# Last layer: second product with tokens on partitions, statistics by batch-norm instructions, transposes back

**Profile.** How to read it: one execution, slowest core, us unless ns; L and a number is a source line. 1 busy time by engine, 2 the same in 40 slices (tenths; PEclk the granted TensorE clock), 3 DMA queues, 4 the chain that set the end, 5 groups by cost and what they waited for, 6 DMA issues and landing times. The chain is left out here.

```text
span 957.2 us, 22122 instructions
## 1 busy us (share of the span) xinstructions
PE 870.9 (91%) x9122; PEld 657.5 (69%) x9146; DVE 696.7 (73%) x797; ACT 507.5 (53%) x705; POOL 457.4 (48%) x303
## 2 busy tenths in 40 slices
PE   4889999999999977778999999999999988999994
PEld 3656666666666635656778877778778867878882
DVE  6576696876968975987887888878887654565457
ACT  4434343443445435667667776668675652544432
POOL 1351231221313532757777678776775572443240
PEclk9989999999999999789999999999999999999997
DMA  9413333233243335000000000000000007655621
GB/s 306 139 40 110 107 113 123 100 111 111 93 130 101 122 112 178 14 14 13 13 13 8 8 14 13 14 12 2 13 14 13 13 2 171 144 140 140 154 67 66
DMA packets 59788, 73.47 MB, mean 77 GB/s; under 512 B 20720, under 2 KB 45296, under 8 KB 59120
## 3 DMA queue, kind: packets, MB, share of 16 engines
q1 hardware_dynamic: 59696, 72.15, 26.8%
HBM read 46.57 MB, written 21.36 MB: 71 GB/s over the span
## 5 line engine op out<-in xcount | busy, mean ns | idle before, releaser
L389 PE MATMUL bank<-norm_hi,ff_hi 128*128 128x512 f32 x256 | 109.4, 427 | 13.8 <-DVE f_h L1454 12.2
L889 ACT ACTIVATE g<-bank 128x512 f32<-128x512 f32 x64 | 38.3, 599 | 153.0 <-PE bank L391 152.9
L390 PE MATMUL bank<-norm_lo,ff_hi 128*128 128x512 f32 x256 | 100.2, 391 | 0.0
L391 PE MATMUL bank<-norm_hi,ff_lo 128*128 128x512 f32 x256 | 100.2, 391 | 0.0
L1230 DVE TENSOR_TENSOR h<-bank,g 128x512 f32<-128x512 f32 x64 | 44.2, 690 | 76.1 <-PE bank L391 75.7
L758 POOL TENSOR_TENSOR pT_lo<-pr,pT_hi 128x1024 bf16<-128x1024 f32 x32 | 80.0, 2506 | 28.3 <-ACT pT_hi L998 28.3
L391 PE MATMUL bank<-norm_hi,k_lo 128*128 128x512 f32 (+1 forms) x256 | 87.9, 343 | 0.0
L1459 DVE TENSOR_TENSOR f_lo<-f_h,f_hi 128x512 fp32r<-128x512 f32 x64 | 71.4, 1116 | 12.5 <-ACT f_hi L1022 12.5
L1454 DVE TENSOR_TENSOR f_h<-bank,f_g 128x512 f32<-128x512 f32 x64 | 43.8, 685 | 50.1 <-PE bank L391 44.5
L389 PEld LDWEIGHTS bank<-norm_hi,ff_hi 128*128 128x128 f32 x256 | 48.2, 188 | 30.3 <-DVE f_h L1454 17.4
L389 PE MATMUL bank<-norm_hi,k_hi 128*128 128x512 f32 x128 | 62.4, 487 | 4.8 <-DVE up_lo L401 2.4
(11 more groups left out here) (231 smaller groups left out, 2628.4 us busy)
## 6 DMA issues: line engine op xcount, KB each, us to landing
raw_a<-in_genW SPq DMA_DIRECT2D x64, 256.0 KB
generated<-raw_b SPq DMA_DIRECT2D x32, 512.0 KB, 3.0
wd<-generated SPq DMA_DIRECT2D x16, 512.0 KB, 5.3
wu<-generated SPq DMA_DIRECT2D x16, 512.0 KB, 7.0
x<-in_xT SPq DMA_DIRECT2D x8, 512.0 KB, 12.9
vB<-vT SPq DMA_DIRECT2D x64, 64.0 KB
out_T<-o SPq DMA_DIRECT2D x16, 256.0 KB, 2.3
raw_a<-in_upT SPq DMA_DIRECT2D x4, 512.0 KB, 7.3
```

Of the source, the lines that this page charges most:

```text
L389: nc.tensor.matmul(out_, w_hi, hi, start=start, stop=False)
L390: nc.tensor.matmul(out_, w_hi, lo, start=False, stop=False)
L391: return nc.tensor.matmul(out_, w_lo, hi, start=False, stop=stop)
L889: nc.scalar.activation(g[:, m % 2], bank[2 * (m % 2)][:], ACT.Gelu).then_inc(g_ready, 1)
```

**Old kernel.**

- median of 3 runs: 958.03 us (957.42 to 962.67)
- the profiled execution's own time: 958.75 us
- span of its profile: 957.2 us
- granted TensorE clock, mean of the span: 0.978
- TensorE matmul busy: 870.9 us (91%)
- VectorE busy: 696.7 us (73%)
- ScalarE busy: 507.5 us (53%)
- GpSimd busy: 457.4 us (48%)

**Reference program.**

```python
# L2: B = 64, L = 64, D = 256, BN = 128
Wd_b = Wd + dWd                       # (B, BN, D)
Wu_b = Wu + dWu                       # (B, D, BN)
down = relu(einsum('bld,bnd->bln', x, Wd_b) + bd)
up = einsum('bln,bdn->bld', down, Wu_b) + bu
x = x + up
# L3
mean = jnp.mean(x, axis=-1, keepdims=True)
var = jnp.mean(jnp.square(x - mean), axis=-1, keepdims=True)
out = (x - mean) * rsqrt(var + 1e-5) * weight + bias
out = (out + tanh(cond @ lin_w.T + lin_b)[:, None, :]) * weight + bias
```

**Patch.** The up product of a chunk now puts tokens on partitions: `narrow` (64 tokens of a batch) is the weight, the batch's `wu` the moving operand with 256 columns, and two batches share the 128 partitions of a bank's part. ScalarE first writes `x` plus the bias `bu` to `xb`, and products of `xb` with an identity matrix put that into the same banks ahead of the up product, which accumulates onto it. VectorE then takes mean and variance of each token along the free axis with `bn_stats` and `bn_aggr`, makes the newton step on 128 x 4 tiles and normalises into `zn`; TensorE transposes `zn` back, and VectorE applies weight and shift from those banks. The products for mean and variance, the tiles `z`, `zs`, `zc`, `zsq`, and GpSimd's part in the last layer go.

```diff
-                        def square_last(c):
-
-                            act.wait_ge(zc_ready, c + 1)
+                        def widen(c):
+
+                            act.wait_ge(f_done, c * 4 + 4)
                             if c > 0:
-                                act.wait_ge(var_ready, c)
-                            nc.scalar.activation(zsq[:], zc[:, c % 2], ACT.Square).then_inc(zsq_ready, 1)
+                                act.wait_ge(ident_ready, c)
+                            for t in range(HALVES):
+                                nc.scalar.activation(xb[:, t], x[:, t, span(c, T)], ACT.Identity, bias=vec[:, BU, t:t + 1]).then_inc(xb_ready, 1)
 
                         def root_last(c):
 
-                            act.wait_ge(var_ready, c + 1)
+                            act.wait_ge(var_ready, c * 4 + 4)
                             if c > 0:
-                                act.wait_ge(l_newton, c * 4)
-                            nc.scalar.activation(l_mse[:], bank[7], ACT.Identity, bias=eps5[:, 1:2], scale=0.5).then_inc(l_root, 1)
-                            act.wait_ge(l_root, c * 3 + 1)
-                            nc.scalar.activation(l_y0[:], l_mse[:], ACT.Abs_reciprocal_sqrt, scale=2.0).then_inc(l_root, 1)
-                            act.wait_ge(l_root, c * 3 + 2)
-                            nc.scalar.activation(l_y15[:], l_y0[:], ACT.Copy, scale=1.5).then_inc(l_root, 1)
+                                act.wait_ge(l_newton, c * 5)
+                            nc.scalar.activation(l_y0[:], l_mv[:, :, 1], ACT.Abs_reciprocal_sqrt, bias=eps5[:, 0:1]).then_inc(l_root, 1)
...
-                        def widen(c):
-
-                            for t in range(HALVES):
-                                dve.wait_ge(up_ready, c * 2 + t + 1)
-                                if t == 0 and c > 0:
-                                    dve.wait_ge(zc_ready, c)
-                                nc.vector.scalar_tensor_tensor(out=z[:, t], in0=bank[4 + t], scalar=vec[:, BU, t:t + 1],
-                                                               in1=x[:, t, span(c, T)], op0=ALU.add, op1=ALU.add).then_inc(z_ready, 1)
-                            dve.wait_ge(z_ready, c * 2 + 2)
+                        def statistics(c):
+
+                            for i in range(4):
+                                dve.wait_ge(up_ready, c * 4 + i // 2 * 2 + 2)
+                                nc.vector.bn_stats(l_stats[:, i], bank[4 + i // 2][:, i % 2 * D:(i % 2 + 1) * D]).then_inc(stats_ready, 1)
+                            for i in range(4):
+                                dve.wait_ge(stats_ready, c * 4 + i + 1)
+                                nc.vector.bn_aggr(l_mv[:, i], l_stats[:, i]).then_inc(var_ready, 1)
+
+                        def newton_last(c):
+
+                            dve.wait_ge(var_ready, c * 4 + 4)
+                            nc.vector.tensor_scalar(l_half[:], l_mv[:, :, 1], 1e-5, 0.5, ALU.add, ALU.mult).then_inc(l_newton, 1)
+                            dve.wait_ge(l_newton, c * 5 + 1)
+                            dve.wait_ge(l_root, c + 1)
+                            nc.vector.tensor_tensor(l_a[:], l_half[:], l_y0[:], ALU.mult).then_inc(l_newton, 1)
+                            dve.wait_ge(l_newton, c * 5 + 2)
+                            nc.vector.tensor_tensor(l_a[:], l_a[:], l_y0[:], ALU.mult).then_inc(l_newton, 1)
+                            dve.wait_ge(l_newton, c * 5 + 3)
+                            nc.vector.tensor_scalar(l_a[:], l_a[:], -1.0, 1.5, ALU.mult, ALU.add).then_inc(l_newton, 1)
+                            dve.wait_ge(l_newton, c * 5 + 4)
+                            nc.vector.tensor_tensor(l_r[:], l_a[:], l_y0[:], ALU.mult).then_inc(l_newton, 1)
+
+                        def normalize_last(c):
+
+                            dve.wait_ge(l_newton, c * 5 + 5)
                             if c > 0:
-                                dve.wait_ge(mean_ready, c)
-                            nc.vector.tensor_tensor(zs[:], z[:, 0], z[:, 1], ALU.add).then_inc(zs_ready, 1)
-
-                        def center(c):
-
-                            dve.wait_ge(mean_ready, c + 1)
-                            if c >= 2:
-                                dve.wait_ge(out_ready, c * 2 - 2)
-                            nc.vector.tensor_tensor(zc[:, c % 2], z[:], over_second(bank[6], HALVES), ALU.subtract).then_inc(zc_ready, 1)
+                                dve.wait_ge(turned_ready, c * 4)
+                            for i in range(4):
+                                nc.vector.tensor_scalar(zn[:, i], bank[4 + i // 2][:, i % 2 * D:(i % 2 + 1) * D], l_mv[:, i, 0:1], l_r[:, i:i + 1],
+                                                        ALU.subtract, ALU.mult).then_inc(zn_ready, 1)
 
                         def finish_last(c):
 
-                            dve.wait_ge(l_newton, c * 4 + 4)
-                            dve.wait_ge(zsq_ready, c + 1)
-                            nc.vector.tensor_tensor(zc[:, c % 2], zc[:, c % 2], over_second(l_nt[:], HALVES), ALU.mult).then_inc(zr_ready, 1)
-                            dve.wait_ge(zr_ready, c + 1)
+                            dve.wait_ge(turned_ready, c * 4 + 4)
                             if c >= 2:
                                 dve.wait_ge(sent[c % 2], c // 2 * 32)
                             for t in range(HALVES):
                                 nc.vector.scalar_tensor_tensor(
                                     out=o[:, c % 2, t].rearrange("p (b k) -> p b k", b=CB),
-                                    in0=zc[:, c % 2, t].rearrange("p (b k) -> p b k", b=CB), scalar=w2[:, t:t + 1],
+                                    in0=bank[6 + t].rearrange("p (b k) -> p b k", b=CB), scalar=w2[:, t:t + 1],
                                     in1=over_tokens(cv[:, SHIFT3, t, span(c, CB)]), op0=ALU.mult, op1=ALU.add).then_inc(out_ready, 1)
...
-                        def up_last(c):
-
-                            pe.wait_ge(wu_ready[c % 2], (c // 2 + 1) * 32)
-                            pe.wait_ge(relu_ready, c + 1)
+                        def widen(c):
+
+                            pe.wait_ge(xb_ready, c * 2 + 2)
                             if c == 0:
                                 pe.wait_ge(sexp, UNITS * 2)
                             else:
-                                pe.wait_ge(z_ready, c * 2)
-                            for t in range(HALVES):
-                                for b in range(CB):
-                                    mm = nc.tensor.matmul(bank[4 + t][:, span(b, L)], wu[c % 2][:, b, t * P:(t + 1) * P], narrow[:, span(b, L)],
-                                                          start=True, stop=True)
-                                mm.then_inc(up_ready, 1)
-
-                        def mean_last(c):
-
-                            pe.wait_ge(zs_ready, c + 1)
+                                pe.wait_ge(zn_ready, c * 4)
+                            for i in range(4):
+                                for t in range(HALVES):
+                                    at = slice(i % 2 * D + t * P, i % 2 * D + (t + 1) * P)
+                                    mm = nc.tensor.matmul(bank[4 + i // 2][:, at], xb[:, t, span(i, P)], ident[:],
+                                                          start=(i % 2 == 0 and t == 0), stop=False, skip_group_check=True)
+                            mm.then_inc(ident_ready, 1)
+
+                        def up_last(c):
+
+                            pe.wait_ge(wu_ready[c % 2], (c // 2 + 1) * 32)
+                            pe.wait_ge(relu_ready, c + 1)
+                            for b in range(CB):
+                                i, e = b // 2, b % 2
+                                mm = nc.tensor.matmul(bank[4 + i // 2][e * L:(e + 1) * L, i % 2 * D:(i % 2 + 1) * D], narrow[:, span(b, L)], wu[c % 2][:, b],
+                                                      start=False, stop=True, skip_group_check=True, tile_position=(0, e * L))
+                                if e == 1:
+                                    mm.then_inc(up_ready, 1)
+
+                        def turn_back(c):
+
                             if c > 0:
-                                pe.wait_ge(zc_ready, c)
-                            nc.tensor.matmul(bank[6], mean1[:], zs[:], start=True, stop=True).then_inc(mean_ready, 1)
-
-                        def variance_last(c):
-
-                            pe.wait_ge(zsq_ready, c + 1)
-                            if c > 0:
-                                pe.wait_ge(l_root, c * 3 - 2)
-                            for k in range(HALVES):
-                                mm = nc.tensor.matmul(bank[7], mean1[:], zsq[:, k], start=(k == 0), stop=(k == 1))
-                            mm.then_inc(var_ready, 1)
+                                pe.wait_ge(out_ready, c * 2)
+                            for i in range(4):
```

(131 more changed lines are left out.)

**Estimate beforehand.** TensorE was taken to pace the closing stretch until 940 us, with a lone chunk's chain in the tail behind; -8 us in the tail, -2 of waits and +1 to +6 of TensorE's work, from 958, gave about 952 us, range 942 to 962.

**After the run.** Change in run time: -1.7%.

The kernel takes 943.66 us (median of 4 runs, 942.3 to 944.6) against 959.04 us for the kernel before in the runs that it was compared with: a ratio of 0.9832, 95% interval 0.9807 to 0.9857, 15.4 us less. The profiled execution took 943.7 us, with a span of 942.2 us.

A forecast was written before the change was run, and what follows sets the result against it.

The forecast's parts named there:

- The up product: TensorE's work per chunk: half the matmuls with 256 moving columns, 16 records in 3.4 us against 3.52 us, no gain.
- Identity products and transposes: TensorE's work per chunk: eight identity products as 16 records, 1.8 to 2.6 us; eight transposes add 1.1 us.
- The feared full cost of each weight load: Unfavourable case on TensorE: every identity product pays its weight load in full, entering the sum as +6 us.
- predicted loss of 0.2 to 1.0 us: TensorE's work per chunk: 6.3 to 7.1 us after the change against 6.1 us before.
- -8 us in the tail: From the end of chunk 6's up product to the end: 28 us become 20 us, newton steps on four columns.
- -2 us of waits: TensorE's waits in the closing stretch, some 2.4 us: some 2 us come back as the chain per chunk shortens.
- +1 to +6 us of TensorE's work: Chunks ahead of the tail: TensorE loses 0.2 to 1.0 us a chunk, 1 to 6 us over them.
- The unfavourable sum of the prediction: Closing stretch: weight loads +6, VectorE's waits for ScalarE's roots +14, tail -4, waits -2, some 971 us; slower given 0.18.
- TensorE sets the pace: Closing stretch from about 800 us: TensorE paces until 940 us, busy 18.9 and 18.7 of 20 us in its idlest windows.
- The predicted 20 us: Tail after: chunk 6 statistics 4.3, chunk 7 identity and up products 5.5, its statistics 4.5, output 1.5, store 4 us.
- the lower clock: Tail, in the unfavourable case: the lower clock takes half of the tail's gain, 4 us.

**Why the gain was larger than predicted: the two halves of the array worked at once.**

**What made the kernel faster.** The closing stretch is cut here in two: from the first down product to the end of the up product of chunk 6, where TensorE works almost without a pause, and the tail behind that. The gain is 15.4 us (959.04 to 943.66 us). Its main part is TensorE's work per chunk, which fell from 6.1 to 4.54 us: the mean and variance products (2.6 us) made room for identity products and transposes (2.66 us), and the up product takes 1.88 instead of 3.52 us. That in turn is so because the matmuls of two batches, with 64 weight columns each, run at the same time in the two halves of the array's columns. With all of them sent to one half, and nothing else moved, the product took 3.60 us and the kernel 956.16 us: some 12 of the 15.4 us hang on the overlap. It is the half that counts and not the address: with the matmuls grouped by half, neighbours in one half wrote different addresses and still started one by one, 0.22 us apart. What is left of the gain with all of them in one half lies in the tail, where a shorter chain of statistics runs alone: 22.7 us behind the up product of chunk 6, against 28.3 us in the kernel before, while the stretch ahead of it was 1.4 us longer than before.

**The up product: the step that failed.** The prediction took the rate of a full-width product, 512 moving columns in 0.43 us a record, halved it for 256 columns, and added sixteen records end to end: 3.4 us, no gain over 3.52 us. The rate was right, as a record alone takes 0.225 us. The adding was wrong. The trace of the kernel after shows the records starting in pairs, one pair every 0.22 to 0.26 us, and sixteen take 1.88 us. The Trainium skill, on the page "TensorEngine Tiling (Array Packing)" under "Key Properties", says that tiles of the array work independently and that different ones can run matmuls in parallel. With 3.60 us in one half against 1.88 us in two, the traces of this case agree. The diff had the two places in the array in `tile_position=(0, e * L)`, which the prediction doesn't mention; it counts one stream.

**Identity products and transposes.** Predicted at 1.8 to 2.6 and 1.1 us, measured at 1.79 and 0.87 us. The feared full cost of each weight load did not come: a record took 0.11 us. With the up product at its measured 3.60 us of one half, TensorE's work per chunk would have been 0.87 + 1.79 + 3.60 = 6.3 us, 0.2 us more than before, the lower end of the predicted loss of 0.2 to 1.0 us. So the up product is what the sum had wrong.

**The sum, term by term.** The prediction added -8 us in the tail, -2 us of waits and +1 to +6 us of TensorE's work ahead of the tail, from 958 to about 952 us. Between the two profiled spans the tail gave 7.3 us, the waits 1.6 us, and TensorE's work fell by 8.9 us instead of growing. The profiled run after had come to the first down product 2.75 us later, in work that the change leaves alone, and that hides a part: 15.0 us are left. The unfavourable sum of the prediction, +6, +14, -4 and -2, makes 972 us from 958 and not 971, which is outside its own range of 942 to 962 us.

**TensorE sets the pace: right.** From the first down product to the end of the up product of chunk 6 the closing stretch fell from 119.95 to 109.50 us. As one window (length, PE, PEld, DVE, ACT and POOL busy, granted clock, DMA), in the kernel before and in the kernel after:

```profile
808.92:928.87 119.95, 116.79 (x703) 97.15 (x701) 61.80 (x75) 57.09 (x72) 45.09 (x33) 1.00 0.59 137
...
811.67:921.17 109.50, 107.93 (x714) 90.84 (x712) 59.80 (x151) 47.61 (x66) 16.62 (x12) 1.00 0.65 151
```

TensorE is busy for 8.9 us less. The times of the products give about as much: seven up products are 11.5 us shorter and six pairs of mean and variance products take 15.5 us away, while seven sets of identity products add 12.5 us and six sets of transposes 5.2 us, as those of chunk 6 lie in the tail; 9.2 us in all. Three runs that changed TensorE's work alone moved this stretch by as much as the work: 6.2 us longer for 0.91 us more a chunk (the matmuls grouped by half), 11.9 us longer for 1.72 us more (all in one half), and 11.1 us shorter for 1.57 us less (seven eighths of the identity products left out; 13.2 us off the time). The freeing of GpSimd, 34 us less busy, bought nothing that shows beside these; no run tried it by itself.

**The waits: right, 1.6 us for 2.** The prediction counted on some 2 us of TensorE's waits, as the chain per chunk gets shorter. In the two windows above TensorE is idle for 3.2 us before and 1.6 us after. The list of who waited for whom in them (us in total, times, longest), before and after, names the waits:

```profile
PE score L2018 <- DVE zs L1545: 3.2, 3, 1.3
...
PE bank L389 <- DVE f_h L1438: 1.6, 2, 0.8
```

The mean product no longer waits for VectorE's sum over the halves (`zs`); in its place the feed-forward records wait a little for their own input `f_h`. The longest wait of the kernel after, 5.0 us, is in the tail, where the last transposes wait for the chain.

A small cost shows in the chain of waits of the kernel after, at the first feed-forward record (L389) behind an up product (L2002) and behind a down product (L1978):

```profile
902.55 1.88 PE score L2002 x16
904.43 0.43 PE bank L389
...
907.41 3.52 PE bank L1978 x32
910.93 0.29 PE bank L389
```

It counts 0.43 us and 0.29 us. The half-width weights of the up product aren't needed for it, as the kernel before has 0.42 us at the same record behind its mean product, whose weights are 128 columns wide:

```profile
875.70 0.86 PE score L2018 x2
876.56 0.42 PE bank L389
```

No run here tells what it is.

**The tail: 7.3 us instead of 8, in part by luck.** From the end of the up product of chunk 6 it took 21.0 us, where 20 were predicted and 28.3 passed before. The predicted 20 us held 5.5 us for the identity and up products of chunk 7, which took 2.02 + 1.88 us thanks to the overlap, and nothing for the transposes of chunks 6 and 7, which took 1.04 and 1.97 us; without the overlap the tail was 22.7 us. The chain of waits of the kernel before, behind the up product of the last chunk:

```profile
938.55 0.70 DVE zs L1545
...
939.30 1.14 PE score L2018 x2
...
940.46 1.23 DVE zc L1552
...
941.72 1.07 ACT zsq L1125
...
942.83 3.39 PE score L2026 x4
```

From the sum over the halves (`zs`) to the variance product these are 7.5 us, done before any root can begin; `bn_stats` and `bn_aggr` do the same in 1.33 + 0.29 us. With the roots and newton steps of the kernel before made on 4 columns instead of 512, 3.4 us left this chain and the time fell from 959.76 to 956.18 us. How the rest of the 7.3 us divides between the statistics and the order of the last outputs was not tried.

**The clock.** That the lower clock would cost something in the tail came true, in a small place: after 4.97 us without matmuls the granted clock was 0.50, the lower of its two levels (1.2 GHz), as this window of the kernel after shows (length, PE, PEld, DVE, ACT and POOL busy, granted clock, DMA):

```profile
935.40:937.40 2.00, 1.95 (x8) 1.18 (x8) 1.22 (x3) 0.00 (x0) 0.00 (x0) 0.50 0.00 0
```

The last eight transposes took 1.97 us there, where they take 0.87 us at full clock. The variance product of the kernel before had lost more there: 3.39 us at a mean granted clock of 0.57, against 1.72 us at full clock.

**What to carry to other kernels.**

When a stationary operand (the weights) has 64 columns, look at where consecutive matmuls sit in the array: two that write different halves of the partitions cost about the time of one (here 1.88 us for sixteen records, against 3.60 us in one half), and their sum must not be taken end to end. Let them alternate: grouped by half, the same matmuls gave back 0.91 of the 1.72 us a chunk that the overlap is worth. Where one engine is full, count that engine's work before and after in records of the same form, and price the lone chain of the tail separately.

**What the runs showed of the hardware.**

- Two products of 4-byte floats with 128x64 weights and 256 moving columns in different halves of the columns: pairs of records start 0.22 to 0.26 us apart, 1.88 us for sixteen; in one half 0.225 us each, 3.60 us for sixteen.
- They need not be neighbours. With all of one half ahead of the other, sixteen records took 2.79 us, and records began to start two at a time some 0.9 us after the first one, when by their distance only about half of the first eight could have started. So records of the second half started ahead of records of the first that stand before them in the program.
- A square-weight record of 128 columns costs 0.11 us in a row of its kind, no more than the records of the down product with 64 moving columns (3.52 us for 32): from 64 to 128 columns the moving operand came free.
